# Two of four attention heads weighted on ScalarE, and the weight split moved into VectorE's wait

### Which function is being tuned?

```python
def _L0_gnn_ref(x, edge_index, weight, attn_l, attn_r):
    xt = jnp.matmul(x, weight).reshape(-1, heads, out_ch)
    row, col = (edge_index[0], edge_index[1])
    alpha_l = jnp.einsum('ehd,hd->eh', xt[row], attn_l)
    alpha_r = jnp.einsum('ehd,hd->eh', xt[col], attn_r)
    alpha = jax.nn.softmax(jax.nn.leaky_relu(alpha_l + alpha_r, 0.01), axis=1)
    tmp = jnp.einsum('nh,nhd->nd', alpha[:n], xt[col[:n]])
    out = jnp.broadcast_to(tmp[:, None, :], (n, heads, out_ch))
    return out.reshape(n, heads * out_ch)
...
x = x + _L0_gnn_ref(_layernorm(x, axis=-1), edge_index, L0_gnn_weight, L0_gnn_attn_l, L0_gnn_attn_r)
# _L0_ffn_ref: softmax of router logits, top 2 of 8, gelu(t @ w1[e] + b1[e]) @ w2[e] + b2[e], weighted and added
x = x + _L0_ffn_ref(_layernorm(x, axis=-1)[None], L0_ffn_router_w, L0_ffn_w1, L0_ffn_b1, L0_ffn_w2, L0_ffn_b2)[0]
```

### What does the change do?

The product of projection and alpha, 128 x 1792 elements in one VectorE instruction, is cut: VectorE does heads 0 and 1 in one instruction, ScalarE heads 2 and 3 in fourteen of 128 x 64, one for each tile and head, with alpha as the scale. ScalarE does them after the exponential of the gap and before its change of table, and waits for alpha first. VectorE waits for both halves ahead of the first sum. The low halves of the two weight pieces of step g-1 are made inside step g, just ahead of that wait, where they stood behind the step; the last step's stay behind it.

```diff
@@ -571,6 +575,15 @@
                 nc.scalar.activation(root[:, only], var[:, only], ACT.Sqrt).then_inc(s_root, 1)
                 nc.scalar.activation(spare[:, 1:2], spare[:, 0:1], ACT.Exp)
 
+            def weigh(g):
+
+                b = g % 2
+                act.wait_ge(s_alpha, g + 1)
+                for t in range(GT):
+                    for h in range(ACT_HEAD, H):
+                        last = nc.scalar.activation(prod[:, t, h, :], xta[:, b, t, h * C:(h + 1) * C], ACT.Copy, scale=alpha[:, t, h:h + 1])
+                last.then_inc(s_prod_act, 1)
+
@@ -612,6 +625,7 @@
                     projection_to_sbuf(nxt + 1)
                 if g > 0:
                     gap_to_exp(g - 1)
+                weigh(g)
                 nc.scalar.activation(spare[:, 1:2], spare[:, 0:1], ACT.Sqrt)
@@ -927,14 +941,16 @@
                 if now:
                     edge.ready()
-                    edge(nc.vector.tensor_tensor(alpha[:], expo[:], total[:].unsqueeze(2).to_broadcast([P, GT, H]), ALU.mult))
+                    nc.vector.tensor_tensor(alpha[:], expo[:], total[:].unsqueeze(2).to_broadcast([P, GT, H]),
+                                            ALU.mult).then_inc(s_alpha, 1)
...
                 if now:
-                    edge.ready()
-                    nc.vector.tensor_tensor(prod[:], xta[:, b, :, 0:D].rearrange("p t (h c) -> p t h c", h=H),
-                                            alpha[:].unsqueeze(3).to_broadcast([P, GT, H, C]), ALU.mult).then_inc(s_prod, 1)
+                    dve.wait_ge(s_alpha, g + 1)
+                    nc.vector.tensor_tensor(prod[:, :, 0:ACT_HEAD, :], xta[:, b, :, 0:ACT_HEAD * C].rearrange("p t (h c) -> p t h c", c=C),
+                                            alpha[:, :, 0:ACT_HEAD].unsqueeze(3).to_broadcast([P, GT, ACT_HEAD, C]),
+                                            ALU.mult).then_inc(s_prod, 1)
@@ -945,8 +961,12 @@
+                if past and now:
+                    for n in pieces_of(g - 1):
+                        piece_lo(n)
                 if now:
                     dve.wait_ge(s_prod, g + 1)
+                    dve.wait_ge(s_prod_act, g + 1)
                     edge(nc.vector.tensor_tensor(half_sum[:], prod[:, :, 0:2, :], prod[:, :, 2:4, :], ALU.add))
@@ -1021,7 +1041,7 @@
                 step(g)
                 if g == 1:
                     pick_constants()
-                if g < GROUPS:
+                if g == GROUPS - 1:
                     for n in pieces_of(g):
                         piece_lo(n)
```

More of the change, by code:

```diff
@@ L85 @@
 RINGS = 3
+ACT_HEAD = 2
 def build(nc, x, src, dst, weight, attn_l, attn_r, router_w, w1, b1, w2, b2, out):
@@ L289, in build @@
         s_exp = sem("scores_exp")
+        s_alpha = sem("alphas_ready")
         s_prod = sem("projections_weighted")
+        s_prod_act = sem("projections_weighted_on_act")
         s_x1 = sem("x1_ready")
```

### What did one profiled run look like?

How to read it: one execution, slowest core, us unless ns; L and a number is a source line. 1 busy time by engine, 2 the same in 40 slices (tenths; PEclk the granted TensorE clock), 3 DMA queues, 4 the chain that set the end, 5 groups by cost and what they waited for, 6 DMA issues and landing times.

```text
span 455.6 us, 11437 instructions
## 1 busy us (share of the span) xinstructions
PE 372.6 (82%) x3546; PEld 331.7 (73%) x3546; DVE 349.7 (77%) x1152; ACT 281.9 (62%) x743; POOL 242.5 (53%) x239
## 2 busy tenths in 40 slices
PE   4869999989899926243999999999998988988840
PEld 3758889879898916232899889999887767777730
DVE  3556999999999996893788788888887767777520
ACT  2345565655655579361676778888776766766620
POOL 8777787878787000004455536555556644654421
PEclk9798888989897855555799999999999999999885
DMA  4382739485666432201233322221222222222100
GB/s 157 93 233 83 221 108 262 142 257 159 225 170 214 131 93 84 84 1 48 73 84 86 80 57 86 84 73 61 82 77 72 85 70 64 84 65 69 59 36 21
DMA packets 18334, 48.23 MB, mean 106 GB/s; under 512 B 4719, under 2 KB 9354, under 8 KB 18276
## 3 DMA queue, kind: packets, MB, share of 16 engines
q0 software_dynamic: 10896, 29.61, 22.0%
q1 hardware_dynamic: 6626, 17.32, 12.4%
q10 hardware_dynamic: 756, 0.58, 0.4%
HBM read 34.42 MB, written 13.07 MB: 104 GB/s over the span
## 4 chain that ended last, share of the span: by engine, by line
PE 40%; DVE 21%; DMA 16%; ACT 10%; issue 6%; POOL 3%; ACTq 1%; DVEq 0%; POOLq 0%
DMA work<-token_table,order 10%; PE bank L1415 10%; PE bank L1398 9%; PE bank L1236 6%; PE bank L1260 4%; PE bank L1362 3%; DMA acc<-in_x_dram,index 3%; DMA out_dram<-acc,order 3%; ACT h L679 3%; PE bank L1227 2%; PE bank L1239 2%; POOL out_dram L512 2%; POOL acc L470 2%; PE bank L1409 2%; DVE work L1081 2%
## 5 line engine op out<-in xcount | busy, mean ns | idle before, releaser
L503 POOL DMA_INDIRECT work<-token_table,order x76 | 74.5, 981 | 103.1 <-DVE order L1112 62.7
L470 POOL DMA_INDIRECT acc<-in_x_dram,index x98 | 113.1, 1154 | 29.8 <-issue 23.0
L1398 PE MATMUL bank<-work,w_hi 128*128 128x128 f16 x1000 | 99.4, 222 | 0.0
L679 ACT ACTIVATE h<-bank,b_col 128x128 f32<-128x128 f32 x250 | 77.3, 360 | 24.4 <-PE bank L1398 24.2
L1398 PE MATMUL bank<-work,w_lo 128*128 128x128 f16 x500 | 92.1, 222 | 0.0
L512 POOL DMA_INDIRECT out_dram<-acc,order x49 | 51.0, 1041 | 72.7 <-DVE acc L1180 31.4
L1398 PEld LDWEIGHTS bank<-work,w_hi 128*128 (+1 forms) x1000 | 83.3, 99 | 3.0 <-DVE work L1146 0.4
L1180 DVE SCALAR_TENSOR_TENSOR acc<-bank,work,acc 128x256 f32<-128x256 f32 (+1 forms) x125 | 60.4, 483 | 19.8 <-PE bank L1415 16.9
L1162 DVE SCALAR_TENSOR_TENSOR h_lo<-h,h_hi 128x256 f16<-128x256 f32 x125 | 52.5, 420 | 26.0 <-ACT h_hi L685 25.1
L1415 PE MATMUL bank<-w_hi,h_lo 128*128 (+1 forms) x250 | 68.9, 275 | 0.0
L1415 PE MATMUL bank<-w_lo,h_hi 128*128 (+1 forms) x250 | 68.7, 275 | 0.0
(11 more groups left out here) (205 smaller groups left out, 723.5 us busy)
## 6 DMA issues: line engine op xcount, KB each, us to landing
token_table<-row_out SPq DMA_DIRECT2D x7, 931.0 KB, 5.1
acc<-in_x_dram SPq DMA_DIRECT2D x7, 784.0 KB
work<-in_L_ffn_w_dram SPq DMA_DIRECT2D x16, 256.0 KB, 5.7
acc<-in_x_dram,index POOLq DMA_INDIRECT x98, 3.1
work<-token_table,order POOLq DMA_INDIRECT x76, 2.8
out_dram<-acc,order POOLq DMA_INDIRECT x49, 2.5
acc<-in_x_dram SPq DMA_DIRECT2D x7, 105.0 KB
w_raw<-in_L_gnn_weight_dram ACTq DMA_DIRECT2D x1, 256.0 KB, 4.2
```

Source lines behind the costliest of these rows:

```text
L470: nc.gpsimd.indirect_dma_start(out=xds[:, t % RING, n, :], out_offset=None, in_=x, in_offset=bass.IndirectOffsetOnAxis(ap=index[:, n, t:t ...
L503: nc.gpsimd.indirect_dma_start(out=rows[:, k % ROWS_RING, :], out_offset=None, in_=table, in_offset=bass.IndirectOffsetOnAxis(ap=order[:, ...
L679: last = nc.scalar.activation(h32[:, i % RINGS, f * P:(f + 1) * P], bank[i % RINGS][:, f * P:(f + 1) * P], ACT.Gelu, bias=bias_of(f), scal ...
L1398: last = nc.tensor.matmul(bank[i % RINGS][:, f * P:(f + 1) * P], first_weights(i, lo, c, f), x2T[:, r, half, c * P:(c + 1) * P], start=(m ...
```

### How long did it take before?

| | us |
|---|---|
| median of three runs | 456.58 (452.98 to 459.7) |
| profiled execution | 457.42 |
| its span | 455.6 |
| TensorE busy in the span | 372.6 (82%) |
| VectorE busy | 349.7 (77%) |
| ScalarE busy | 281.9 (62%) |
| GpSimd busy | 242.5 (53%) |

### Did it help?

The edit cost 8.4% of the run time.

The kernel after takes 494.66 us (491.01 to 497.28, 10 executions) against 456.23 us (452.98 to 459.7, 10 executions): a ratio of 1.0836, with a 95% interval of 1.0791 to 1.0881. It is 38 us slower.

What follows compares the result with a forecast made beforehand. The prediction took the steps as bound almost equally by TensorE and VectorE; 7 us lost to ScalarE's delay, less 1.5 gained, plus 1 in step 5, made 6.5, taken as 5.5: 462 us, 455 to 468 in 8 of 10 cases.

Steps and rivals of the forecast that it cites:

- the first link of the mechanism: On ScalarE, fourteen small copies stand ahead of the change of table, so copies of transposed tiles come 2.3 us later.
- Where ScalarE is on the chain this is paid nearly in full: ScalarE's delay costs 2.3 us each in steps 0 and 1 and the last step, together 7 us.
- The steps in the middle: Three steps bound by VectorE: TensorE has some 1.5 us idle in each; gain 0.5 us a step, 1.5 us.
- the sum: Over the seven steps: 7 - 1.5 + 1 = 6.5 us lost, taken as 5.5 us.
- The size of the block: ScalarE's fourteen copies of 64 fp32 columns: estimated 0.165 us each, 2.3 us a step.
- The gain on VectorE: VectorE's product of 1.93 us halves, taking 0.97 us out of each step.
- move to the place where VectorE would wait for ScalarE: The weight pieces on VectorE, 1.20 us, go where VectorE would be waiting for ScalarE.
- A part of the stalls will hide in waits for gathers: Some stalls fall in gather waits already there, so 6.5 us lost is taken as 5.5 us.

### Why was the prediction wrong?

The forecast was 462 us, 455 to 468; the kernel took 494.66. The direction was right, and the first link of the mechanism too, but the size was too small by a factor of seven. The steps in order:

- **The main cause of the outcome.** ScalarE's fourteen small instructions stand in one block of 3.44 us ahead of copies that TensorE needs. TensorE stands still for up to 3.7 us in a step, and then runs at 1.2 instead of 2.4 GHz for several us. Over the steps TensorE's idle time grew by 20.2 us and its busy time by 18.8 us, together the 39.0 us by which that stretch grew. The same block with its results unused, so that nobody waits for it, still gave 497.56 us; the same work spread between the copies gave 468.68 us; without it, the product all on VectorE, it was 460.73 us. Each of these kernels, and the kernel after, holds the move of the weight pieces, which alone costs about 5.5 us.
- **"Where ScalarE is on the chain this is paid nearly in full", in three steps of seven: this failed.** It was paid in all seven. The steps in the middle were taken as bound by VectorE, with 1.5 us of idle time on TensorE to absorb the delay, and were booked as a gain of 0.5 us each. But the copies of tiles serve TensorE, and TensorE works only one tile ahead of them; before the change that one tile just covered the change of table, with waits of at most 0.3 us. Whatever is put ahead of the same copy comes on top nearly undiminished, in every step, whichever engine the chain of waits had named. The changes of table behind the block were 20 to 22 us apart in steps 0 to 5, and are 25 to 29 us apart now; TensorE's standstills, 3.28 to 3.69 us, have the length of the block. With seven instructions in the block instead of fourteen, 1.77 us long, TensorE stood still for 1.55 to 2.02 us in each of these six steps, and the kernel took 473.2 us.
- **The lower clock was not in the sum at all**, though the kernel before already ran its steps at a mean granted clock of 0.88. Filling TensorE's standstill with fifteen matmuls that nothing reads brought the kernel after from 494.66 to 476.28 us: by the ratios to the kernel before, 1.0836 and 1.0463, 17 us, nearly half of the loss. In the kernel after the granted clock is 0.58 of full behind the standstill of step 1, with the filler 1.00. The mean clock over the steps fell from 0.88 over 124 us to 0.79 over 163 us, which by these rounded means is 30 and 68 us at half clock; half of the 38 us between them is 19 us, and TensorE's busy time grew by 18.8. About 24 us at half clock, 12 us of cost by estimate, lie right behind the six standstills. The rest lies elsewhere, some of it behind the router's twenty-eight matmuls of 8 columns, where the clock fell before the change too, and how the longer steps lengthened it stays open. The Trainium skill, TensorE: Matmul & The Clock Gate, section "What's actually happening", says "the default state is throttled, and activity releases the throttle". By that rule a new standstill in a dense stretch costs more than its length, and behind the standstills this trace agrees (1.00 through it, 0.58 behind it). The Trainium skill, TensorE: Matmul & The Clock Gate, section "Terms", puts the penalty at the throttled time times the share of pulses withheld; that gives an estimate of 19 us for the 38 us more at half clock, and the trace has 18.8 us more of busy time.
- **The size of the block, 2.3 us estimated, was 3.44 us.** The estimate came from copies scaled by a constant, 0.146 us each in a row; here the scale is a column of alpha, and they took 0.246 us each: 0.335 us for one, and a start every 0.239 us (3.44 less 0.335, over 13). The Trainium skill, ScalarE: Activation LUTs, section "What ACT_TABLE_LOAD costs", gives 186 ns plus 0.833 ns a column for an instruction with constants, 93 ns more for each operand that is a column, and an overlap of 93 ns back to back. For 64 columns that is an estimate of 332 ns for one and of 239 ns from start to start; the trace has 335 and 239.
- **The gain on VectorE** was there as work (the product fell from 2.02 to 1.08 us) and bought nothing: in the kernel after VectorE waits 17.1 us for ScalarE's half, 17.3 us for the router's logits and 12.6 us for the exponentials, where the last two were 0.2 and 4.9 us before the change (up to 160 us). With VectorE freed of the wait for ScalarE's half the kernel was no faster (497.56 us).
- **The weight pieces "move to the place where VectorE would wait for ScalarE": this held in the kernel after**, where VectorE waits 2.91 us more behind them in step 1. Without ScalarE's half there is no wait there, and the move alone costs 1.2% (0.5 to 1.9), a cost that the sum did not have.
- **"A part of the stalls will hide in waits for gathers":** before, TensorE's waits for gathers came to 3.0 us between 35 and 160 us, so no more than that could hide, against 20 us of new idle time.

### What carries over to other kernels?

Before moving work to an engine because it has idle time on average, ask what stands behind the new work in that engine's order and who waits for it; idle time elsewhere in the step does not help. Work for an in-order engine that feeds another is better laid between the transfers than in one block ahead of them: spread in twos and fours the same fourteen instructions cost about 8 us (5 of them in the last step, where they stayed in one block), in one block 37. And a standstill of TensorE in a dense stretch should be priced at its length plus the slower matmuls behind it: in this kernel 20.2 us more idle time came with 18.8 us more busy time, and filler in the standstills gave 17 us back.

### What did the runs show of the hardware?

- TensorE's granted clock fell to half behind each of six standstills of 3.28 to 3.69 us, and not during them: in step 1 it was 1.00 through the standstill from 69.0 to 72.6 us and 0.58 from 73 to 77 us. With half the block the clock stayed at 1.00 behind the standstills of 1.55 and 1.75 us, and fell to 0.51 to 0.58 behind four of 1.93 to 2.02 us.
- The clock also fell with TensorE counted as busy all the time: 1.00 from 53 to 59 us, then 0.50 from 60 to 66 us, with the router's twenty-eight matmuls of 8 columns between (3.27 us from 56.26 us on). The kernel before has the same, 1.00 from 47 to 53 us and 0.51 from 55 to 61 us.
- Matmuls whose results nothing reads, put in the standstill, kept the clock at 1.00 behind it and made the kernel 17 us faster. An fp32 matmul of 128x128 took 0.22 us at the full clock and stands in the trace as two instructions.
- A ScalarE instruction on 64 columns takes 335 ns when its scale is a column of an array, and in a row one starts every 239 ns, fourteen in 3.44 us.
